# A top-k mixture layer on one core: blocks of the shared layer moved about the search, lists built in quarters, gathers parted from scatter-adds

### What does this kernel compute?

```python
def _L0_ffn_ref(x, gate_w, w1, b1, w2, b2, sw1, sb1, sw2, sb2):
    ...
    logits = jnp.einsum('gsd,de->gse', xg, gate_w)
    probs = jax.nn.softmax(logits, axis=-1)
    flat_probs = probs.transpose(2, 0, 1).reshape(En, T)
    scores, tok_idx = jax.lax.top_k(flat_probs, cap)
    xf = x.reshape(T, Dn)
    toks = xf[tok_idx]
    h = jax.nn.gelu(jnp.einsum('ecd,edh->ech', toks, w1) + b1[:, None, :])
    y = jnp.einsum('ech,ehd->ecd', h, w2) + b2[:, None, :]
    y = y * scores[..., None]
    routed = jnp.zeros_like(xf).at[tok_idx.reshape(-1)].add(y.reshape(-1, Dn))
    shared = jax.nn.gelu(xf @ sw1 + sb1) @ sw2 + sb2
    out = (routed + shared).reshape(Bn, Sn, Dn)
    return out
```

### What does the change do?

The mixture alone changes. The search runs beside seven blocks with five places for its small matmuls in each; the lists are made in four quarters and handed on in two sides of eight experts; nine shared blocks stand ahead of the lists (7 + 2), none beside them, seven behind, and those seven are summed by VectorE and stored from SyncE's queue. The token rows have sixteen buffers, the weighed rows four; GpSimd issues all sixteen gathers and then all sixteen scatter-adds, with indices read from the lists themselves. Loops are unrolled.

```diff
-    BITS, BIT_BLOCKS = 30, 10
+    COUNTS = (5, 4, 4, 4, 5, 4, 4)
+    BITS, BIT_BLOCKS = sum(COUNTS), len(COUNTS)
+    EARLY = BIT_BLOCKS + 2
...
-    RING = 4
+    TOKS, YS = 16, 4
...
             @block.sync
...
+                for side in range(SIDES):
+                    sp.wait_ge(s["tokT_ready"], side + 1)
...
+                    sp.wait_ge(s["written"], 16 * QS * (side + 1))
+                    sp.dma_start(back[:, side, :], places[ES * side:ES * (side + 1), 1:1 + CAP]).then_inc(s["back_in"], 16)
+                for n in range(EARLY, E_):
+                    sp.wait_ge(s["late_sum"], n - EARLY + 1)
+                    sp.dma_start(h2r[:, n], y[:, n % 2]).then_inc(s[f"late{n % 2}"], 16)
...
             @block.gpsimd
...
+                def gather(e):
+
+                    pool.wait_ge(s["lists_ready"], e // ES + 1)
+                    after(pool, s["tok_Tc"], e - TOKS + 1)
+                    gate(e)
                     for c in range(CC):
...
+                        pool.indirect_dma_start(out=tok[:, e % TOKS, c, :], out_offset=None, in_=table[:, :],
+                                                in_offset=bass.IndirectOffsetOnAxis(ap=lists_sb[:, e, c:c + 1], axis=0)).then_inc(s[f"tok_in{e % TOKS}"], 16)
...
+                def scatter(e):
 
                     pool.wait_ge(s["y_ready"], e + 1)
                     after(pool, s["scattered"], 16 * CC * e)
-                    gate(gates)
+                    gate(E_ + e)
                     for c in range(CC):
...
+                        pool.indirect_dma_start(out=h2[:, :], out_offset=bass.IndirectOffsetOnAxis(ap=lists_sb[:, e, c:c + 1], axis=0),
+                                                in_=y[:, e % YS, c, :], in_offset=None, compute_op=ALU.add).then_inc(s["scattered"], 16)
+                for e in range(E_):
+                    gather(e)
+                for j in range(2):
+                    pool.wait_ge(s[f"stored{j}"], 16 * among(j, 0, EARLY))
+                    pool.wait_ge(s[f"late{j}"], 16 * among(j, EARLY, E_))
+                for e in range(E_):
+                    scatter(e)
...
             @block.tensor
...
+                def down(n, w, free, taken, between=None):
                     pe.wait_ge(s["gelu"], 4 * n + 4)
...
                     for c in range(CC):
...
+                        last = chunk(n, w, c)
+                        if between and c in (1, 3):
+                            between[c // 2]()
                     last.then_inc(s["down"], 1)
...
+                n = BIT_BLOCKS
+                shared(n, n % 2, [none, totals, none, none, sel_total])
+                shared(n + 1, (n + 1) % 2, [turn_first, turn_ranks(2), none, none, none])
+                pe.wait_ge(s["r_out1"], 1)
+                rows(0, 0, GC)
+                rows(1, 0, GC)
+                groups()
+                turn_list(0)
+                turn_back(0)
+                rows(2, 0, GC)
+                rows(3, 0, GC)
+                turn_list(1)
+                shared(EARLY, EARLY % 2, [none, lambda: turn_back(1), none, none, none], "y_raw", EARLY)
+                for n in range(EARLY + 1, E_):
+                    shared(n, n % 2, [none] * 5, "late_sum", n - EARLY)
...
             @block.vector
...
+                hots(0)
+                hots(1)
+
                 st.link(nc.vector.tensor_scalar(edge[:, :], incl[:, CP - 1:ST:CP], off[:, 0:1], None, ALU.add))
...
+                numbered(0)
+                hots(2)
+                listed(0)
+                hots(3)
+                numbered(1)
+                listed(1)
...
+                for n in range(EARLY, E_):
+                    late(n)
```

More of the change, by code:

```diff
@@ L754, in mixture @@
                               list_ready list_T tokT_ready written back_in back_T lists_ready
[L755 to L760, removed]
+                              w_s_in x_in0 x_in1 h1_in0 h1_in1 h1_b2 up gelu down y_raw y_sum stored0 stored1 late_b2 late_sum late0 late1
+                              spare w_in0 w_in1 pool_gate tok_T tok_Tc scattered y_b2 y_ready """ + " ".join(f"tok_in{n}" for n in range(TOKS))))
         of_expert = sb("of_expert", [P, P]); before = sb("before", [P, P]); ident = sb("ident", [P, P])
@@ L785, in mixture, with visits, among @@
         chunk_sets = ((4, 0, 4), (5, 4, 1))
[L787 to L797, removed]
+        def visits(n, k):
+            return n // 2 + 1
+        def among(k, first, last):
+            return sum(n % 2 == k for n in range(first, last))
         with nc.Block() as block:
@@ L808, in load @@
                 def load(n, k):
-                    after(sp, s["y_sum"], n - 1)
+                    if isinstance(n, int) and n > EARLY + 1:
+                        sp.wait_ge(s["late_sum"], n - EARLY - 1)
+                    else:
+                        after(sp, s["y_sum"], n - 1)
                     sp.dma_start(xT[:, k, :], xfT[:, bass.ds(n * CAP, CAP)]).then_inc(s[f"x_in{k}"], 16)
                     sp.dma_start(h1_s[:, k], h1r[:, bass.ds(n, 1)].rearrange("p i c k -> p (i c) k")).then_inc(s[f"h1_in{k}"], 16)
-                rounds(sp, load, E_, 2)
+                for n in range(EARLY + 2):
+                    load(n, n % 2)
@@ L826, in _ @@
[L826 to L830, removed]
+                for side in range(SIDES):
+                    sp.wait_ge(s["tokT_ready"], side + 1)
+                    for q in range(QS):
+                        sp.dma_start(pl[QS * side + q], tokT[q * HI:(q + 1) * HI, side, :].rearrange("h (k l) -> h k l", l=LO)).then_inc(s["written"], 16)
+                    sp.wait_ge(s["written"], 16 * QS * (side + 1))
+                    sp.dma_start(back[:, side, :], places[ES * side:ES * (side + 1), 1:1 + CAP]).then_inc(s["back_in"], 16)
@@ L832, in _ @@
+                for n in range(EARLY, E_):
+                    sp.wait_ge(s["late_sum"], n - EARLY + 1)
+                    sp.dma_start(h2r[:, n], y[:, n % 2]).then_inc(s[f"late{n % 2}"], 16)
+                    if n + 2 < E_:
+                        load(n + 2, n % 2)
+                for e in range(2, E_):
+                    weights(e, e % 2)
             @block.gpsimd
@@ L846, in shared @@
                     pool.dma_start(h2r[:, bass.ds(n, 1)].rearrange("p i c k -> p (i c) k"), y[:, k]).then_inc(s[f"stored{k}"], 16)
-                rounds(pool, shared, E_, 2)
+                for n in range(EARLY):
+                    shared(n, n % 2)
                 def gate(n):
@@ L868, in scatter @@
                     for c in range(CC):
[L869 to L879, removed]
@@ L896, in up, with chunk, shared @@
                     last.then_inc(s["up"], 1)
-                def down(n, w):
+                def chunk(n, w, c):
                     w2 = parts(w)[1]
+                    for j in range(4):
+                        last = nc.tensor.matmul(ps[0:CP, 4 + c // 4, (c % 4) * D:(c % 4 + 1) * D], hT[:, j, c * CP:(c + 1) * CP],
+                                                w2[:, j, :], start=(j == 0), stop=(j == 3))
+                    return last
+                def down(n, w, free, taken, between=None):
                     pe.wait_ge(s["gelu"], 4 * n + 4)
-                    after(pe, s["y_raw"] if isinstance(n, int) and n <= E_ or not isinstance(n, int) and w is w_s else s["y_b2"],
-                          n if isinstance(n, int) and n <= E_ or not isinstance(n, int) and w is w_s else n - E_)
+                    after(pe, s[free], taken)
                     for c in range(CC):
-                        for j in range(4):
-                            last = nc.tensor.matmul(ps[0:CP, 4 + c // 4, (c % 4) * D:(c % 4 + 1) * D], hT[:, j, c * CP:(c + 1) * CP],
-                                                    w2[:, j, :], start=(j == 0), stop=(j == 3))
+                        last = chunk(n, w, c)
+                        if between and c in (1, 3):
+                            between[c // 2]()
                     last.then_inc(s["down"], 1)
-                def shared(n, k, between):
-                    pe.wait_ge(s[f"x_in{k}"], 16 * visits(n, k, 2, 2))
+                def shared(n, k, between, free="y_raw", taken=None):
+                    pe.wait_ge(s[f"x_in{k}"], 16 * visits(n, k))
                     for m in range(2):
@@ L916, in shared @@
                         between[m]()
-                    down(n, w_s)
-                    between[2]()
+                    down(n, w_s, free, n if taken is None else taken, between[2:4])
+                    between[4]()
                 pe.wait_ge(s["consts_in"], 128)
@@ L938, in bits @@
                 def bits(n, k):
[L939 to L945, removed]
+                    first = sum(COUNTS[:n])
+                    shared(n, k, [count(first + m) if m < COUNTS[n] else none for m in range(5)])
+                none = lambda: None
+                for n in range(BIT_BLOCKS):
+                    bits(n, n % 2)
                 def totals():
@@ L969, in groups @@
```

(156 more changed lines are left out.)

77 lines of the change are left out of this document (25 added, 52 removed).

### What does the profiler show before the change?

One profiled execution on the slowest core, in us unless ns is written; L12 is line 12 of the kernel. 1 busy time (PEld: TensorE's weight loads), 2 busy tenths in 40 slices (PEclk: granted clock), 3 DMA queues, 4 the chain that ended last, 5 costly groups with the idle time before them and its releaser, 6 DMA issues.

```text
span 3371.2 us, 86963 instructions
## 1 busy us (share of the span) xinstructions
PE 2209.4 (66%) x25233; PEld 1709.4 (51%) x25233; DVE 2459.4 (73%) x17722; ACT 1691.5 (50%) x4798; POOL 1732.6 (51%) x4170
## 2 busy tenths in 40 slices
PE   9997788588776646664565665656656656556564
PEld 3444666477766534453344544445444444444443
DVE  0002988657211157777799999999999999999997
ACT  0001333222011145554577777777677776777774
POOL 0001444233278846665455566655666555665554
PEclk9998766688688856665565566666666666666665
DMA  8772222321133311111000000000000000000000
GB/s 343 289 302 83 75 68 70 72 60 57 43 70 70 63 26 33 33 36 28 5 8 7 9 8 7 7 7 9 8 7 7 7 9 8 7 7 7 7 9 7
DMA packets 163834, 166.57 MB, mean 49 GB/s; under 512 B 42949, under 2 KB 148471, under 8 KB 159673
## 3 DMA queue, kind: packets, MB, share of 16 engines
q1 hardware_dynamic: 143393, 146.00, 13.1%
q0 software_dynamic: 17312, 17.92, 2.7%
q10 hardware_dynamic: 3064, 1.86, 0.2%
HBM read 130.51 MB, written 35.18 MB: 49 GB/s over the span
## 4 chain that ended last, share of the span: by engine, by line
DVE 27%; PE 16%; ACT 6%; issue 3%; POOL 0%; DVEq 0%; ACTq 0%; POOLq 0%
PE pr_ps L1497 7%; DVE pr_si L1738 6%; DVE pr_sw L1728 6%; DVE pr_oh_lo L1787 5%; DVE pr_sv L1733 4%; PE pr_ps L1449 4%; PE pr_ps L1506 4%; ACT pr_qs L1560 3%; DVE pr_w_hi L1791 2%; DVE pr_oh_hi L1785 1%; PE pr_ps L1450 1%; ACT pr_fi L1595 1%; DVE pr_w L1789 1%; ACT pr_hln L1547 1%; ACT pr_xT L1555 1%
## 5 line engine op out<-in xcount | busy, mean ns | idle before, releaser
L1497 PE MATMUL pr_ps<-pr_w_hi,pr_oh_lo 128*32 128x8 f16 x16640 | 269.0, 205 | 286.5 <-DVE pr_o L1804 268.5
L1497 PEld LDWEIGHTS pr_ps<-pr_w_hi,pr_oh_lo 128*32 128x32 f16 x16640 | 264.5, 158 | 297.8 <-DVE pr_w_hi L1791 284.3
L1619 ACT ACTIVATE pr_apart<-pr_lo,pr_minus 128x256 f16<-128x256 uint16 x780 | 317.4, 497 | 0.0
L1456 PE MATMUL pr_ps<-of_ident,pr_q 128*128 128x128 f32 x260 | 72.3, 434 | 351.4 <-ACT pr_q L1569 351.4
L148 PE MATMUL em_ps<-em_x,em_w 128*128 128x512 f32 x576 | 254.2, 600 | 7.4 <-DMA em_x<-in_x_main 7.4
L1464 PE MATMUL pr_ps<-pr_kblk,pr_qT 128*128 128x256 f32 x520 | 224.4, 606 | 29.6 <-ACT pr_qT L1575 29.6
L1456 PEld LDWEIGHTS pr_ps<-of_ident,pr_q 128*128 128x128 f32 x260 | 46.5, 217 | 375.9 <-issue 345.4
L1738 DVE FIND_INDEX8 pr_si<-pr_sv,pr_sw 128x8 uint32<-128x64 f32 x1040 | 203.4, 219 | 0.0
L1724 DVE FIND_INDEX8 pr_si<-pr_sv,pr_s 128x8 uint32<-128x64 f32 x1040 | 203.4, 219 | 0.0
L1728 DVE MATCH_REPLACE8 pr_sw<-pr_sv,pr_s 128x64 f32<-128x64 f32 x1040 | 202.4, 203 | 0.0
L186 DVE SCALAR_TENSOR_TENSOR em_tokT<-em_ps,em_bias,em_pos 128x512 f32<-128x512 f32 x16 | 12.0, 751 | 259.9 <-PE em_ps L137 251.9
(11 more groups left out here) (327 smaller groups left out, 7545.5 us busy)
## 6 DMA issues: line engine op xcount, KB each, us to landing
em_x<-in_x_main SPq DMA_DIRECT2D x16, 2560.0 KB, 13.6
em_x<-in_x_main SPq DMA_DIRECT2D x16, 1536.0 KB, 7.0
mx_w_e<-in_w_ffn SPq DMA_DIRECT2D x16, 578.0 KB, 4.0
a_x<-h SPq DMA_DIRECT2D x64, 130.0 KB
a_xr<-h SPq DMA_DIRECT2D x64, 130.0 KB
h<-a_h SPq DMA_DIRECT2D x64, 130.0 KB
em_x<-in_x_main SPq DMA_DIRECT2D x16, 512.0 KB, 3.8
h<-em_tok POOLq DMA_DIRECT2D x16, 260.0 KB, 9.9
```

The source lines that it names most:

```text
L1497: last = nc.tensor.matmul(ps_w[g * 32:(g + 1) * 32, u * HI * SPLIT:(u + 1) * HI * SPLIT], oh_lo[:, :, c], w_hi[:, :, :, c].rearrange("p a ...
L1619: last = nc.scalar.activation(apart[:, e - e0, :], lo[:, :], ACT.Abs, bias=minus[:, e:e + 1])
```

### What were the times without the change?

| what | value |
|---|---|
| median of 3 runs | 3378.57 us (3376.35 to 3380.63) |
| profiled execution | 3373.19 us, span 3371.2 us |
| TensorE granted clock, mean | 0.677 of full speed |
| busy over the whole span | TensorE 66%, VectorE 73%, ScalarE 50%, GpSimd 51% |
| GpSimd, scatter-adds (L869) | x77, 124.9 us busy, 1622 ns each |
| GpSimd, gathers (L860) | x85, 84.8 us busy, 998 ns each |
| TensorE, `down` of all experts (L906, w_e) | x640, 95.0 us busy |
| TensorE, `up` of all experts (L894, w_e) | x256, 64.0 us busy |
| TensorE, `rows` (L987) | x320, 41.7 us busy |

### Did it help?

The edit saved 2.2% of the run time.

The changed kernel takes 3303.62 us (median of 4 runs, 3298.67 to 3303.93) against 3377.89 us for the kernel before: ratio 0.9776, interval 0.9759 to 0.9793, so 74 us faster. The profiled execution took 3303.81 us, with a span of 3302.2 us.

The account below looks back on a forecast made before the run. GpSimd's queue was to bound the routed part: first scatter-add at 932 us plus 15 x 11.8 puts the last at 1109 against 1181.32, 72 us earlier, nothing behind changed; forecast 3308 us, range 3288 to 3332.

Parts of the forecast that it names:

- The pace of the loop: Routed part, GpSimd's queue: with the gathers out of the loop, an expert's scatter-adds take 11.8 us instead of 16.3.
- Its sum: Routed part, first to last scatter-add: 15 x 4.5 = 67 us less.
- Who is the limit: Routed part: GpSimd stays the limit; TensorE needs about as much or a little less, 9.3 us a block plus turning tokens.
- The search: Mixture's search: with five places in a block no step waits 3.9 us for its small matmul, 10 x 3.5 = 35 us less.
- What becomes of the search's gain: First scatter-add at about 932 us against 941.74: seven late blocks, 65 us, leave little of the 35; gathers end about then.
- Behind the loop: After the last scatter-add: nothing changes.

### Why was the prediction right?

The main cause: GpSimd's single queue of indirect transfers sets the pace of the mixture's second half, before and after. The change lets this queue begin 97 us earlier, counted from the mixture's start (172.1 instead of 268.8 us), so that its sixteen gathers, 105 us (824 to 929), pass while TensorE is busy with other work: the lists of the second eight experts (to 838), the seven late shared blocks (840 to 905) and the first experts. Behind them only scatter-adds are left, 12.0 us an expert instead of 16.3. Of the 97 us, 46 come from the search; the rest from lists made in two sides with no shared block beside them. Two runs show that both the order and the earlier start are needed. With GpSimd's old order put back into the changed kernel, it took 3353.89 us, 50 us more. With the new order put into the old kernel alone, that one took 3389.13 us, 11.5 us more than before, because the gathers had nothing to hide behind. A third run prices the parts of the earlier start. The changed kernel with the old search put back took 3346.24 us; it differs from the old kernel with the new order in its lists and the places of its shared blocks, so these are worth 43 us (3389.13 less 3346.24), and the new search another 43 (less 3303.62). The split is rough, since the traced search was some 9 us longer in the former of these two kernels.

Point by point:

- **The pace of the loop.** The prediction read 11.8 us an expert from the last two scatter-adds of the old trace, where no gather stands between. Measured: 12.0 us on average, 9.3 us from the first issue to the end of the fifth, the rest the wait for landing and the gate. The step held. After the fifth issue GpSimd stands still for 1.93 us before the gate (the tiny addition ahead of each expert's transfers); in the old order the gather filled that wait. The Trainium skill (Perfetto Trace Analysis, "DMA Instruction — SWDGE (GPSIMD)") says that the profile's interval of such an instruction ends when its descriptors are written, not when its data have moved; the trace agrees, with those 1.93 us. So taking out a gather of 6.5 us shortened the interval by 4.3 us only.
- **Its sum.** It named 15 x 4.5 = 67 us, which is too much: the last of the old intervals was 11.8 us already, and it was the one that the new interval had been read from, so only 14 could shrink (and the last of these 14 held a seventeenth gather, x85 against 16 x 5 in the table of the kernel before, which the changed kernel does not issue at all). Its final figure, a last scatter-add at 932 + 15 x 11.8 = 1109 us, takes the loop at 177 us instead of 239.6, which is 62.6 us less. Measured: 180.3 us, 59.3 us less.
- **Who is the limit.** GpSimd, as expected: with one of the five scatter-adds of each expert left out the kernel fell by 35 us. TensorE's granted clock did rise, from a mean of 0.82 in the old routed part to 0.97 in the first 130 us of the new, where an expert took it 9.1 us; over the whole new loop (929 to 1109) it was 0.89. From 1035 on TensorE was busy for 26 of 74 us only, at a clock of 0.73, behind VectorE, which waited up to 9.73 us for the scatter-adds to free a buffer.

Windows of the routed part, of the kernel before and then of the changed one (window and length; busy time of TensorE, its weight loads, VectorE, ScalarE and GpSimd; granted clock; DMA share, GB/s):

```profile
945.00:1165.00 220.00, 147.52 (x835) 131.33 (x833) 40.96 (x151) 38.64 (x56) 180.69 (x163) 0.82 0.36 70
```

```profile
905.00:1035.00 130.00, 119.11 (x810) 104.15 (x809) 37.26 (x128) 36.80 (x54) 93.06 (x76) 0.97 0.42 85
```

- **The search.** Predicted: 35 us shorter, all from the waits for TensorE. Measured: 46.0 us (133.6 to 87.6). The waits gave 32.3 us, near the forecast; the term left out is 13.7 us in which one tiny VectorE instruction (L1071 before, L1105 after) had been held for up to 2.3 us at a time, until an addition of GpSimd ended (the last section shows one). Two of VectorE's groups in the search, before and then after:

```profile
L1071 DVE TENSOR_TENSOR mx_cand<-mx_thr,mx_bit 128x1 int32<-128x1 int32 x30 | 18.5, 617 | 11.4 <-DVE mx_thr L1077 11.2 <-DVE mx_pr L1066 0.2
...
L1076 DVE SCALAR_TENSOR_TENSOR mx_kept<-mx_ps,mx_cand 128x1 f32<-128x1 f32 x30 | 4.8, 158 | 48.7 <-PE mx_ps L935 48.7
```

```profile
L1105 DVE TENSOR_TENSOR mx_cand<-mx_thr,mx_bit 128x1 int32<-128x1 int32 x30 | 4.8, 160 | 11.4 <-DVE mx_thr L1111 11.2 <-DVE mx_pr L1100 0.2
L1110 DVE SCALAR_TENSOR_TENSOR mx_kept<-mx_ps,mx_cand 128x1 f32<-128x1 f32 x30 | 4.8, 159 | 16.4 <-PE mx_ps L947 16.4
```

- **What becomes of the search's gain.** Here the prediction had the right size for a partly wrong reason. It put the first scatter-add at 932 us, because seven late shared blocks on TensorE would give back what the search saves, with the gathers ending at about the same time. Measured: 929.4 us, which is 925.7 with the mixture's start put where it was before, and the gathers set it. The late blocks ended at 905.2 us, the first expert was ready at 923.9, the last gather had been issued at 929.0. So the blocks came second, but by 5 us only: one block of 9.1 us more would have set the time. What is given back is 80.6 us of gathers put ahead of the first scatter-add. As long as the blocks come second, the search counts in full: with the old search put back into the changed kernel, and three late blocks fewer behind it, the kernel took 3346.24 us, 43 us more, while the first expert was ready 29 us before its scatter-add. That the search, the lists and the queue's order are each worth 40 to 50 us in this kernel, and together 74, is no contradiction: they are links of one chain, and the order has nothing to hide in without the other two.
- **Behind the loop** the prediction expected no change; the way from the last scatter-add to the next layer grew by 2.2 us. The old kernel with the new order alone shows it too (17.7 us instead of 15.6), so it comes with the rewritten routed part; why, no run shows.

The errors nearly cancel, and that is luck. The final figure took 3 us too much for the loop (62.6 against 59.3) and 2.2 us too much for what follows it, and 6 us too little for the first scatter-add (9.7 us earlier, 941.74 less 932, against 16.0 measured from the mixture's start): 72 us less were added up, 73.1 measured in the mixture. Taken from the 3378.57 us before, 72 us give about 3307; that the prediction wrote 3308 it does not explain, and 3303.6 were measured.

### What carries over to other kernels?

Where one queue issues both the loads and the stores of a loop, take the interval from a place in the trace where one of the two is missing. Then ask where the work that is taken out will run: it is free only in time in which that queue would otherwise stand idle, and what makes that time (here the faster search and the blocks put behind the lists) is worth as much as the new order. An experiment that undoes one half has to be sized from the new code: giving the changed kernel's search ten blocks again lengthened it by 17 us only, where the old search was 46 us longer. And a change that touches one layer is compared by the length of that layer: with those ten blocks the kernel took 8 us more, but the mixture in its trace 14.8.

### What did the runs show of the hardware?

VectorE and GpSimd hold each other up, in both directions. In the changed kernel the small gate ahead of the first gather, 0.18 us as a rule, took 8.44 us, until VectorE's one-hot rows for the last quarter were done (818.91 + 4.98 = 823.89; the gate ended at 823.93). GpSimd's timeline and VectorE's:

```profile
815.49 8.44 POOL L866 TENSOR_TENSOR mx_gate_out<-mx_gate_in 16x1 f32<-16x1 f32 x1 [31.75 <-DVE mx_lists L1166]
```

```profile
815.30 3.72 DVE L1146 TENSOR_SCALAR mx_hot_hi<-mx_hi,mx_row_no 104x320 bf16<-104x320 uint16 x17
818.91 4.98 DVE L1148 TENSOR_SCALAR mx_hot_lo<-mx_lo 104x320 bf16<-104x320 uint16 x32
```

With the search beside ten blocks the gate went through in 0.38 us and the first two gathers in 1.13 us each, beside VectorE's same train of instructions, and the third gather was held instead, 5.40 us; in three other runs it was held 5.62 us. Each time it ended within 0.15 us of the train's end. What lets one instruction through and holds the next, no run shows. In the old search it is VectorE that is held, by GpSimd's additions of 1.54 us (706.98 + 1.54 = 708.52, and the held instruction ends at 708.55); the other six held instructions of L1071 end within 0.04 us of such an addition too:

```profile
706.27 2.28 DVE L1071 TENSOR_TENSOR mx_cand<-mx_thr,mx_bit 128x1 int32<-128x1 int32 x1 [0.39 <-DVE mx_thr L1077]
```

```profile
706.98 1.54 POOL L841 TENSOR_TENSOR mx_h_s<-mx_h_s,mx_w_s 104x640 f32<-104x640 f32 x1
```

The Trainium skill (SBUF — State Buffer, "Who interferes with whom") describes a pair of memory ports that the two engines share: where VectorE uses both ports for one input, the engine that issues first keeps the other out for its whole instruction, and a VectorE instruction with two inputs in SBUF meets GpSimd's reads there as well. The ends that fall together within 0.04 us agree with that, though the trace does not show which ports an instruction used; but the gate was held through a train of back-to-back VectorE instructions, 8.44 us, where one lasts 0.16 to 0.22 us on average (4.98 us for 32, 3.72 us for 17). No run took this wait away whole. The changed kernel would gain from it at most until the first expert is ready, 5 us (929.0 less 923.9); in the run with fewer scatter-adds, where 5.62 us on a gather stand in place of 8.44 on the gate, the first scatter-add came 4.5 us earlier, counted from the mixture's start.
